# Causal attention with row maxima: score operands from six bfloat16 terms to three rounded-fp32 terms, with new grouping and order of the work

**Profile.** The page is one execution under the profiler, slowest core; times in us unless marked ns, Lnnn a source line. Parts: engine busy times, 40 slices in busy tenths (PEclk is TensorE's granted clock), DMA queues, the critical chain, the costliest instruction groups (busy, mean ns, idle before and its releaser), DMA issues. The chain is left out here.

```text
span 2025.8 us, 33092 instructions
## 1 busy us (share of the span) xinstructions
PE 1672.8 (83%) x12293; PEld 802.4 (40%) x12388; DVE 1204.5 (59%) x2492; ACT 934.3 (46%) x1829; POOL 275.1 (14%) x307
## 2 busy tenths in 40 slices
PE   6887626674589999999999999999786199999997
PEld 3554414442122322323232322322276066666665
DVE  4886668872787887878777887877064021212121
ACT  3652314443066666666666666667734011111111
POOL 1002115566100000000000000000001400000000
PEclk9998758897589999999999999999985599999999
DMA  3001012134711623615040403000083611111110
GB/s 103 3 3 43 12 59 69 67 104 126 101 54 40 120 74 49 133 20 92 4 72 4 68 7 58 16 4 9 8 259 111 154 29 34 30 39 31 39 32 19
DMA packets 86032, 116.42 MB, mean 57 GB/s; under 512 B 27762, under 2 KB 66034, under 8 KB 84851
## 3 DMA queue, kind: packets, MB, share of 16 engines
q1 hardware_dynamic: 76258, 99.02, 20.7%
q0 software_dynamic: 7312, 12.88, 2.6%
q10 hardware_dynamic: 2304, 2.41, 0.4%
HBM read 67.18 MB, written 47.48 MB: 57 GB/s over the span
## 5 line engine op out<-in xcount | busy, mean ns | idle before, releaser
L965 DVE TENSOR_REDUCE mxTB<-PS 128x1 f32<-128x512 f32 (+3 forms) x1280 | 693.3, 603 | 188.8 <-PE PS L1034 95.7
L939 ACT ACTIVATE PRTB<-PS 128x512 f32<-128x512 f32 (+3 forms) x1280 | 608.4, 537 | 277.9 <-PE PS L1065 156.5
L1065 PE MATMUL PS<-stkTB 97*128 97x512 bf16 (+7 forms) x1186 | 353.9, 351 | 5.6 <-ACT PRTB L939 3.4
L1080 PE MATMUL PS<-PRTB,V 128*17 128x512 f32 (+3 forms) x2560 | 295.9, 534 | 41.5 <-ACT OTTB L947 31.6
L1028 PE MATMUL PS<-stkTB 64*128 64x512 bf16 (+3 forms) x1280 | 237.3, 368 | 53.5 <-DMA stkTB<-ptB_dram 28.7
L1473 PE MATMUL PS<-WV,xTD 128*128 x560 | 249.0, 598 | 0.9 <-DVE xTD L1425 0.9
L1443 DVE TENSOR_TENSOR uD<-sgD,PS 128x1024 f32<-128x1024 f32 x35 | 42.7, 1221 | 258.6 <-PE PS L1473 258.6
L1028 PEld LDWEIGHTS PS<-stkTB 64*128 64x128 bf16 x1280 | 61.9, 93 | 335.5 <-DVE mxTB L965 230.6
L1065 PEld LDWEIGHTS PS<-stkTB 97*128 97x128 bf16 (+1 forms) x1280 | 112.6, 98 | 181.8 <-ACT PRTB L939 124.5
L1473 PEld LDWEIGHTS PS<-WV,xTD 128*128 128x128 f32 x560 | 104.9, 192 | 120.0 <-issue 119.9
L1376 ACT ACTIVATE uTD<-PS 128x1024 f32<-128x1024 f32 x35 | 35.8, 1023 | 241.2 <-PE PS L1485 241.2
(11 more groups left out here) (147 smaller groups left out, 1783.7 us busy)
## 6 DMA issues: line engine op xcount, KB each, us to landing
stkTB<-ptB_dram SPq DMA_DIRECT2D x192, 128.0 KB, 8.6
ptB_dram<-PBPB SPq DMA_DIRECT2D x8, 1536.0 KB, 5.9
xs_dram<-ZRTB SPq DMA_DIRECT2D x5, 1795.5 KB, 22.7
xsD<-xs_dram SPq DMA_DIRECT2D x35, 256.5 KB, 2.6
WV<-wv_dram SPq DMA_DIRECT2D x4, 2048.0 KB, 12.1
X<-x_dram SPq DMA_DIRECT2D x8, 512.0 KB, 9.1
x1d_dram<-X SPq DMA_DIRECT2D x8, 512.0 KB, 2.9
y0d_dram<-ADPB SPq DMA_DIRECT2D x2, 2048.0 KB, 12.1
```

What stands on the lines that cost most here:

```text
L939: act.activation(PR[:, n % NP, off:QC], pS[n % 3][:, off:QC], ACT.Exp).then_inc(e_done, 1)
L965: dve.reduce_max(mx[:, par, TC * (2 * p + x) + i, k:k + 1], s[:, 0:w], AX.X).then_inc(m_got, 1)
L1065: last = pe.matmul(o[:, off:QC], stk[rows, g % NPAR, 1, e, kt * P:(kt + 1) * P], stk[rows, g % NPAR, 0, e, c * QC + off:(c + 1) * QC], sta ...
L1080: last = pe.matmul(pO[HD * j:HD * j + VW, off:QC], V[:, NT * b + kt, HG * hg + j, :], PR[:, (E * s + j) % NP, off:QC], start=kt == 0, stop ...
```

**Old kernel.**

- time, median of 3 runs: 2031.49 us (2030.26 to 2035.11)
- profiled execution: 2027.75 us, span 2025.8 us, mean granted TensorE clock 0.918
- PE busy: 1672.8 us (83%)
- PE weight loads busy: 802.4 us (40%)
- DVE (VectorE) busy: 1204.5 us (59%)
- ACT (ScalarE) busy: 934.3 us (46%)
- POOL (GpSimd) busy: 275.1 us (14%)

**Computes.**

```python
q, k, v = jnp.split(qkv, 3, axis=-1)           # (B, T, n_head, D) each
q = q * cos + _rotate_half(q) * sin
k = k * cos + _rotate_half(k) * sin
scores = jnp.einsum('bqhd,bkhd->bhqk', q, k) / jnp.sqrt(jnp.float32(D))
causal = jnp.tril(jnp.ones((T, T), dtype=bool))
scores = jnp.where(causal, scores, jnp.float32(-1e+30))
p = jax.nn.softmax(scores, axis=-1)
y = jnp.einsum('bhqk,bkhd->bqhd', p, v).reshape(B, T, C)
```

**Modification.** The projecting phase transposes q and k in fp32 (four blocks instead of twelve), ScalarE writes the transposed block rounded to `float32r`, and VectorE subtracts that from the block to get the second part; GpSimd and ScalarE no longer split anything. The stacks hold three pairs of parts in `float32r` (48 rows, and one for the maximum), one head of a pair at partition 0 and the other at partition 64, also for the scores proper, which took 97 or 128 rows of the whole array before. The causal masks are added as `float32r` matmuls, in two halves of 64 rows. One VectorE reduction takes the maxima of both heads of a pair, from two PSUM banks, and each step has exactly two such pairs. The value matmuls of a step come in two halves of the columns, one after each pair of scores (the first step of a chunk excepted). Chunks come in the order 2, 1, 3, 0, with a diagonal part in the middle of the longest. The maxima's stores and loads are issued by SyncE instead of GpSimd. Rows of the tokens for the experts are padded from 513 to 528 floats. The diff, cut:

```diff
-NTERM = 6
...
-TERMS = [[0, 0, 1, 1, 0, 2], [0, 1, 0, 1, 2, 0]]
-NMAX = 4
-HALF_ROWS = NMAX * D
-FIRST_ROW = [0, HALF_ROWS]
-REST_ROW = [HALF_ROWS, 0]
-M_ROW = [HALF_ROWS + (NTERM - NMAX) * D, (NTERM - NMAX) * D]
-ROWS = [M_ROW[0] + 1, P]
+PARTS_Q = [0, 0, 1]
+PARTS_K = [0, 1, 0]
+R_BASE = [0, 64]
+R_MAX = 3 * D
 N = B * NT
-XW = 2 * C + 1
+XW = 2 * C + P // 8
...
-        PB = sb("PB", [P, 2, 12, QC], BF16)
+        PB = sb("PB", [P, 2, 8, QC], FP32R)
...
                 pool.wait_ge(ro_ready, n + 1)
                 if n >= 2:
-                    pool.wait_ge(hi_ready, n - 1)
-                    pool.wait_ge(r1_ready, n - 1)
+                    pool.wait_ge(pt_done, n - 1)
                 pool.tensor_tensor(qk[:, n % 2, :], ra[:, n % 2, :], rb[:, n % 2, :], ALU.add).then_inc(qk_ready, 1)
 
-            total(0)
-            for n in range(N + 1):
-                if n < N:
-                    pool.wait_ge(hi_ready, n + 1)
-                    if n >= 2:
-                        pool.wait_ge(mid_ready, n - 1)
-                        pool.wait_ge(lo_ready, n - 1)
-                    pool.tensor_tensor(r1[:, n % 2, :], qk[:, n % 2, :], parts[:, n % 4, 0, :], ALU.subtract)\
-                        .then_inc(r1_ready, 1)
-                if n + 1 < N:
-                    total(n + 1)
-                if n:
-                    m = n - 1
-                    pool.wait_ge(mid_ready, n)
-                    pool.tensor_tensor(parts[:, m % 4, 2, :], r1[:, m % 2, :], parts[:, m % 4, 1, :], ALU.subtract)\
-                        .then_inc(lo_ready, 1)
+            for n in range(N):
+                total(n)
...
-            def high(n):
+            def values(n):
                 act.wait_ge(qkv_done, n + 1)
                 act.activation(V[:, n, :, 0:D], pV[n % 2].rearrange("p (h d) -> p h d", h=H), ACT.Copy).then_inc(v_ready, 1)
-                act.wait_ge(qk_ready, n + 1)
-                if n >= 4:
-                    act.wait_ge(pt_done, n - 3)
-                act.activation(parts[:, n % 4, 0, :], qk[:, n % 2, :], ACT.Copy).then_inc(hi_ready, 1)
-            def middle(n):
-                act.wait_ge(r1_ready, n + 1)
-                act.activation(parts[:, n % 4, 1, :], r1[:, n % 2, :], ACT.Copy).then_inc(mid_ready, 1)
 
             def parts_out(n):
                 k, i = divmod(n, TC)
                 act.wait_ge(pt_done, n + 1)
                 if k >= 2:
                     act.wait_ge(pt_stored[k % 2], 16 * (k // 2))
-                act.activation(PB[:, k % 2, 6:12, i * P:(i + 1) * P], pP[1], ACT.Copy).then_inc(pba_ready, 1)
+                act.activation(PB[:, k % 2, 0:4, i * P:(i + 1) * P], pP[n % 2], ACT.Copy).then_inc(pba_ready, 1)
...
-                dve.tensor_copy(PB[:, k % 2, 0:6, i * P:(i + 1) * P], pP[0]).then_inc(pbd_ready, 1)
+                dve.wait_ge(pba_ready, n + 1)
+                dve.tensor_tensor(PB[:, k % 2, 4:8, i * P:(i + 1) * P], pP[n % 2],
+                                  PB[:, k % 2, 0:4, i * P:(i + 1) * P].bitcast(FP32), ALU.subtract).then_inc(pbd_ready, 1)
...
             def transpose_parts(n):
-                pe.wait_ge(lo_ready, n + 1)
-                if n:
-                    pe.wait_ge(pbd_ready, n)
-                    pe.wait_ge(pba_ready, n)
-                for k in range(12):
-                    a, f = divmod(k, 4)
-                    last = pe.transpose(pP[k // 6][:, k % 6, :], parts[:, n % 4, a, f * P:(f + 1) * P], IDB[:, :])
+                pe.wait_ge(qk_ready, n + 1)
+                if n >= 2:
+                    pe.wait_ge(pbd_ready, n - 1)
+                for f in range(4):
+                    last = pe.transpose(pP[n % 2][:, f, :], qk[:, n % 2, f * P:(f + 1) * P], IDF[:, :])
...
+        LEAD = 20
+        PVLAG = 2
+        NPAR = 2
+        NY = 4
+        CHUNKS = [2, 1, 3, 0]
+        FULL = 2 * TC
+        def with_diagonal(full, diagonal):
+            return full[:FULL] + diagonal + full[FULL:]
+        STEPS = [(c, kt, max(0, kt - TC * c) * P) for c in CHUNKS
+                 for kt in with_diagonal(list(range(TC * c)), list(range(TC * c, TC * (c + 1))))]
+        PAIRS = [(c, i, k, p) for c in CHUNKS
+                 for i, k in with_diagonal([(i, k) for i in range(TC) for k in range(c)], [(i, c) for i in reversed(range(TC))])
+                 for p in range(HG // 2)]
         NS = len(STEPS)
...
+        assert len(PAIRS) == 2 * NS
+        BEGIN = [min(s for s in range(NS) if STEPS[s][0] == c) for c in CHUNKS]
+        LAST = [max(s for s in range(NS) if STEPS[s][0] == c) for c in CHUNKS]
+        TAKEN = [max(n for n in range(2 * NS) if PAIRS[n][0] == c) // 2 - LEAD for c in CHUNKS]
+        MROW = {t + 2: q for q, t in enumerate(TAKEN)}
+        RESULT = {s + PVLAG + 3: q for q, s in enumerate(LAST)}
+        def width(c, i, k):
             return min(QC, P * (TC * c + i + 1) - QC * k)
 
...
+        def beside(s):
+            items = []
+            if 0 <= s + LEAD < NS * GG:
+                g, r = divmod(s + LEAD, NS)
+                items += [("scores", g, n) for n in (2 * r, 2 * r + 1)]
+            for base in range(s // NS * NS - NS, s // NS * NS + 3 * NS, NS):
+                if 0 <= base < NS * GG and s - base in MROW:
+                    items.append(("maxima", base // NS, MROW[s - base]))
+                if 0 <= base < NS * GG and s - base in RESULT:
+                    items.append(("results", base // NS, RESULT[s - base]))
+            return items
+        FIRST, END = -LEAD, NS * GG + PVLAG + 4
+        order = [item for s in range(FIRST, END) for item in beside(s)]
+        place = {item: n for n, item in enumerate(order)}
...
-        stk = sb("stk", [P, NPAR, 2, HG, T], BF16)
+        stk = sb("stk", [P, NPAR, 2, HG // 2, T], FP32R)
+        stk32 = stk[:, :, :, :, :].bitcast(FP32)
...
+        HV = sb("HV", [P, 2, P], FP32R)
+        MQ = sb("MQ", [P, 2, P], FP32R)
+        MK = sb("MK", [P, 2, P], FP32R)
...
-        pM = [PS[:, i, :] for i in range(4)]
+        pM = [PS[:, 2 * i:2 * i + 2, :] for i in range(2)]
...
-                for n in range(NTERM):
+                for n in range(len(PARTS_Q)):
                     for a in range(2):
-                        rows = pt[b, 4 * TERMS[a][n] + 2 * a + half, r0:r0 + HG * D, :]\
-                            .rearrange("(j x d) t -> x d j t", x=2, d=D)
+                        part = (PARTS_Q, PARTS_K)[a][n]
+                        rows = pt[b, 4 * part + 2 * a + half, r0:r0 + HG * D, :].rearrange("(j x d) t -> x d j t", x=2, d=D)
                         for x in range(2):
-                            r = FIRST_ROW[x] + n * D if n < NMAX else REST_ROW[x] + (n - NMAX) * D
-                            sp.dma_start(stk[r:r + D, g % NPAR, a, x::2, :], rows[x])\
-                              .then_inc((stk_loaded if n < NMAX else rest_loaded)[g % NPAR], 16)
+                            r = R_BASE[x] + n * D
+                            sp.dma_start(stk32[r:r + D, g % NPAR, a, :, :], rows[x]).then_inc(stk_loaded[g % NPAR], 16)
+            def maxima(g, q):
+                n = NC * g + q
+                c = CHUNKS[q]
+                sp.wait_ge(nmr_ready, n + 1)
+                sp.dma_start(m_dram[n], nmr[:, n % 2, :]).then_inc(m_stored, 16)
+                if g >= NPAR:
+                    sp.wait_ge(s_done, E * NS * (g - NPAR + 1))
+                sp.wait_ge(m_stored, 16 * (n + 1))
+                if n:
+                    sp.wait_ge(m_loaded, 32 * n)
+                m = m_dram[n].rearrange("(p x i) s -> x p (i s)", x=2, i=TC)
+                for x in range(2):
+                    r = R_BASE[x] + R_MAX
+                    sp.dma_start(stk32[r:r + 1, g % NPAR, 0, :, c * QC:(c + 1) * QC], m[x].unsqueeze(0)).then_inc(m_loaded, 16)
...
+            for s in range(FIRST, END):
+                if s > 0 and s % NS == 0 and s // NS + 1 < GG:
+                    load_stacks(s // NS + 1)
+                for kind, g, q in beside(s):
+                    if kind == "maxima":
+                        maxima(g, q)
+                    if kind == "results":
+                        results(g, q)
+                        if later:
+                            dst, rows = later.pop(0)
+                            sp.dma_start(dst, rows).then_inc(early_done, 16)
...
-            def take_scores(g, c, pair, n):
-                i, k, p = pair
-                par = (NC * g + c) // MC % 2
-                for x in range(2):
-                    dve.wait_ge(m_put, n + x + 1)
-                    s = pM[(n + x) % 4]
-                    w = width(c, pair)
-                    dve.reduce_max(mx[:, par, TC * (2 * p + x) + i, k:k + 1], s[:, 0:w], AX.X).then_inc(m_got, 1)
-            def take_maxima(g, c, n):
+            def take_scores(g, m, n):
+                c, i, k, p = PAIRS[m]
+                q = NC * g + CHUNKS.index(c)
                 dve.wait_ge(m_put, n + 1)
-                q = (NC * g + c) // MC
```

(181 more changed lines are left out.)

187 lines of the change are left out of this document (68 added, 119 removed).

**After the run.** The kernel now needs 4.8% more time.

| | before | after |
|---|---|---|
| median of 4 runs | 2032.35 us | 2122.73 us (2120.23 to 2150.81) |
| ratio to before, 95% interval | | 1.0475 (1.0387 to 1.0564) |
| span of the profiled execution | 2025.8 us | 2122.6 us |
| mean granted TensorE clock | 0.918 | 0.834 |
| first exponential of the causal phase | 564.8 us | 524.2 us |

The whole difference of 97 us lies in front of the last exponential: the phase of the exponentials takes 138 us more, and it begins 41 us earlier.

A forecast was written before the change was run, and what follows sets the result against it. The prediction took TensorE to bound the causal phase, with VectorE close behind. From 2031 us it took 147 us for the causal steps and 7 us for the projecting phase, about 1877 us, range 1800 to 1970 us.

The forecast's parts named there:

- float32r streams like bfloat16: TensorE, causal phase: at bfloat16's rate the four scores of a step become two pairs, 0.6 us instead of 1.0 us.
- The strongest risk that the prediction named: TensorE, causal phase: float32r takes twice the time per column, 2.9 us a step, about 2080 us; slower overall had 0.14.
- 2.3 us a step after, 2.76 before, 147 us in all: Causal phase: three engines near 2 us, with waits 2.3 us a step, 0.46 us less, over 320 steps about 147 us.
- the sum for a step: TensorE, causal phase: from 2.57 us to 2.1 to 2.2 us a step, after savings on scores and costs of halves, masks.
- A reduction of two heads saves 150 ns, and leaves VectorE 1.9 us a step instead of 2.2: VectorE, causal phase: about 150 ns of a reduction is fixed; two fewer a step save 0.3 us, leaving 1.9 us.
- Nothing for the order of chunks: Order of the chunks of queries: allowed no gain or loss in the forecast time.
- The projecting phase gives 5 to 10 us: Projecting phase: two of three GpSimd operations, the longest chain of a tile, go; 5 to 10 us allowed.

**Why the prediction was wrong.**

**The cause of the slowdown is TensorE's clock.** The step that failed: the prediction took TensorE's full clock for granted and reckoned only with how many microseconds of matmuls a step has. (A step is one key tile against up to 512 queries, with four exponentials; there are 320.) With the change 38% of the causal phase ran at 1.2 GHz (mean granted clock 0.81 from the first to the last exponential, 1.00 before). A step took 2.74 us in the stretches at full clock and 4.54 us in those at half. 393 us at half clock are 393 / 4.54 = 87 steps, each 1.8 us too long: some 156 us. The phase grew by 138 us (896.7 to 1034.7), so without the loss it would have been shorter than before by about 18 us. The sum of the two prices checks: 87 x 4.54 + 233 x 2.74 = 1033 us. The forecast, 147 us off a phase of 896.7, left 750 us for it. Steps of 2.74 us instead of 2.3 would have made 877, so 127 us of the miss are the step at full clock and 156 us are the clock.

**What makes it fall.** The change puts the scores of two heads on the two halves of the array at the same time, so TensorE streams fewer columns for the same result. In the kernel before, with its bfloat16 operands, the order of matmuls alone (two scores one after another) left the clock at 1.00; half-height scores in that order, with two of the six products and the maximum left out, lowered it to 0.95 and took the phase from 926.6 to 1003.2 us. In the changed kernel, scores back at full height (each the sum of two heads) took the share of time at half clock from 38% to 16%. Both tie the fall to the half-height scores. Both also compute other numbers than the kernels they are held against; that the numbers play no part is assumed, not shown.

The trace shows when the clock falls: in front of ten of 15 falls VectorE is busy over 4.5 of 5 us and TensorE 4.04 to 4.49, so TensorE waits, 0.47 or 0.48 us at a time for a double reduction before nine of the 15; behind one of them TensorE is busy 5.0 of 5 us and the others half. A wait alone doesn't do it: the kernel before kept its clock with TensorE busy 3.83 of 5 us. That the pairs and the waits act together is my reading of the traces; no run has the pairs without the waits.

Once at half clock TensorE is the bound again, and it stayed there up to 58 us at a time, and up to 195 us in the changed kernel with one more full-height matmul a step that computes nothing. Why it stays isn't shown. The Trainium skill, "TensorE: Matmul & The Clock Gate", What's actually happening, says that the throttled state is the default and that activity releases it; the two levels, and falls that follow waits, agree with that. But by the profile's busy share the engine was at 99.7% in a stretch of 100 us that stayed at half clock (with the extra matmul), so busy time as the profile draws it isn't what was missed there.

**Half-height scores in bfloat16 explain only a part of it.** They lowered the clock to 0.95, not to 0.81. They were pairs in time only on the 24 wide steps of 40, for on the diagonal ones (those that hold the causal mask) a full-height mask came between. The rest has to do with what only the changed kernel has: pairs on all steps, float32r weight loads of 183 ns against 97 ns at full clock, masks as four small matmuls, reductions of two heads at once. No run parts these. Masks over the full height in bfloat16, in a kernel with the extra matmul, shortened the step at neither clock; in the shorter executions the clock was higher (0.886 against 0.857 over the whole kernel) and 43 us were gained, from median to median of all executions only 10 us. The same page, under Weight-path perf modes, says that the fast weight load needs 128 columns and a type other than FP32; 97 against 183 ns for the same 128 columns agree, if float32r counts as FP32 there, which the page doesn't say. In a diagonal step the loads follow each other every 0.11 us, six pairs in half a step, five of them here:

```profile
904.00 0.19 PEld L1040 LDWEIGHTS PS<-MKTB,HVTB 64*128 64x128 f32 x2
904.11 0.19 PEld L1043 LDWEIGHTS PS<-MKTB,HVTB 64*128 64x128 f32 x2
904.22 0.19 PEld L992 LDWEIGHTS PS<-stkTB 48*128 48x128 f32 x2
904.34 0.19 PEld L997 LDWEIGHTS PS<-MQTB,HVTB 64*128 64x128 f32 x2
904.45 0.19 PEld L1000 LDWEIGHTS PS<-MQTB,HVTB 64*128 64x128 f32 x2
```

**Step by step.**

- *float32r streams like bfloat16.* Right: a pair over 512 columns gives way after 0.34 us at full clock. The strongest risk that the prediction named, float32r at half the rate, didn't happen. The kernel got slower in a way that it didn't name at all.
- *2.3 us a step after, 2.76 before, 147 us in all.* Wrong even at full clock: 2.74 against 2.84 us, 32 us over 320 steps. The second step that failed is the sum for a step, TensorE's matmul time less 0.4 us for the scores, with 0.1 us each for halves and masks. Value halves alone cost 31 us in the kernel before, the grouping of scores 30 us; with the grouping, half-height scores didn't shorten a full-clock step (2.94 and 2.98 us). In a stretch of 75 us at full clock PE was still shown busy for 72.3 us. By kind of step, at full clock, from one step's first exponential to the next: the 192 wide ones went from 3.07 to 2.56 us in the mean, about the 0.46 us foreseen, but the 128 diagonal ones from 2.41 up to 2.90 us. They now carry four small mask matmuls for each two scores, and two double reductions where the kernel before gave them less of the maxima's work than the wide steps; no run parts the two.
- *A reduction of two heads saves 150 ns, and leaves VectorE 1.9 us a step instead of 2.2.* Wrong in what it leaves, though the durations say 142 ns. Consecutive reductions overlap in their durations: ten single ones took 6.07 us, five double ones over as much 5.78, so 0.06 us a pair. VectorE's work in the phase fell only from 684 to 666 us, to 2.08 us a step. Two full double reductions are 2.3 us of a wide step's 2.56 at full clock. So VectorE is nearly the bound there, and TensorE's waits for it are those that stand before most falls of the clock.
- *Nothing for the order of chunks.* Wrong to leave out, and in favour of the change: with the old order alone put back the kernel took 2208.6 us (2154.0 to 2244.0), with a clock of 0.70 in the phase.
- *The projecting phase gives 5 to 10 us.* Too small: the first exponential came 41 us earlier (564.8 to 524.2 us), where q and k are split in two parts as they leave PSUM rather than in three by GpSimd. The last store of the parts was issued at 439.1 us against 488.5, so the gain lies in front of the stacks' loads; that these are half as many (96 against 192) didn't shorten the way from there to the first exponential (85 us against 76). No run isolates what in the projecting phase gave it. It is the one gain that stayed whole.

**Open.** Why values in one piece cost the changed kernel another 162 us (124 us in the shortest execution) by a clock of 0.71, while in the kernel before the halves did nothing to it; which of pairs on all steps, weight loads, masks and double reductions takes the clock from 0.95 to 0.81; and whether the changed kernel with the clock held would really end near 2123 - 156 = 1967 us. The attempt to hold it, one full-height matmul a step that computes nothing, cost 0.5 us a step at full clock and ended at 2241.1 us. No run sets apart what the double reductions do to the waits, for instance with single ones in the changed kernel.

**What to carry to other kernels.**

TensorE's clock is part of the sum: before a change that gives TensorE less to do, ask what it will then wait for. When VectorE and ScalarE are at 80% and 68% already, TensorE freed of work doesn't run far ahead; it waits, and here a waiting TensorE came back at half speed and was the bound again. Price the new schedule at both clocks, and read the granted clock before the busy shares, which were 96% with the clock at 1.00 and 98% at 0.50. And take the cost of an instruction that runs back to back from a row of them together, not from the duration of one.

**What was not expected of the hardware.**

- The same program has two paces: 2.74 us a step with the clock at 1.00, 4.54 us at 0.50, with stretches at half of up to 58 us in the changed kernel (from 690 us on) and 195 us with an extra matmul a step that computes nothing, while PE is shown busy for 98% and 99.7% of them.
- Undoing a part of the change that costs time by itself made the kernel slower: value halves cost 31 us in the kernel before (one execution), and their removal 162 us in the changed one.
- A bfloat16 matmul over 512 columns at full height, put among half-height ones, cost 0.5 us a step (2.74 to 3.23 us at full clock), twice what a full-height score took among its like in the kernel before (0.25 us).
- VectorE reductions out of PSUM overlap in their recorded durations: 0.68 us each, but ten in 6.07 us, so 0.60 us from start to start; one over two banks is 1.22 us by itself and 1.14 us from start to start.
